# When the expert weights are loaded beside layer 0's attention: one at a time, and later ones from the feed-forward on

**Profile.** The page is one execution under the profiler, slowest core; times in us unless marked ns, Lnnn a source line. Parts: engine busy times, 40 slices in busy tenths (PEclk is TensorE's granted clock), DMA queues, the critical chain, the costliest instruction groups (busy, mean ns, idle before and its releaser), DMA issues.

```text
span 285.1 us, 8541 instructions; the slowest of 8 cores (280.2 to 285.1 us)
## 1 busy us (share of the span) xinstructions
PE 265.8 (93%) x3246; PEld 196.8 (69%) x3246; DVE 187.9 (66%) x604; ACT 162.8 (57%) x345; POOL 64.8 (23%) x163
## 2 busy tenths in 40 slices
PE   7895999899999998999999999999999997999993
PEld 3633765899887656999885545899845663644893
DVE  2697396776468993556889584578799924663223
ACT  2836678766666579324345748633547872462561
POOL 8163112215002018302211011405021102020200
PEclk9999799999999999999999999999999999999999
DMA  3059688986472820000257000000460000000000
GB/s 90 0 181 240 205 219 144 218 302 99 156 229 69 254 82 2 2 1 2 60 163 244 36 2 2 2 3 0 154 216 2 2 2 5 0 2 0 2 2 9
DMA packets 11527, 24.29 MB, mean 85 GB/s; under 512 B 2608, under 2 KB 6336, under 8 KB 11200
## 3 DMA queue, kind: packets, MB, share of 16 engines
q1 hardware_dynamic: 11200, 23.62, 30.1%
q10 hardware_dynamic: 288, 0.13, 0.2%
HBM read 21.32 MB, written 2.42 MB: 83 GB/s over the span
## 4 chain that ended last, share of the span: by engine, by line
PE 67%; DVE 14%; issue 8%; ACT 4%; POOL 3%; DMA 2%; SPq 1%; POOLq 0%; DVEq 0%; ACTq 0%
PE PS L1608 19%; PE PS L1619 12%; DVE NM L1199 10%; PE PS L1556 9%; PE PS L1536 5%; PE PS L1516 4%; PE PS L1533 3%; PE PS L1488 2%; PE PS L1418 2%; DMA M<-in_mask 2%; ACT PT L1006 2%; PE PS L1565 2%; PE PS L1462 1%; ACT KOPS L962 1%; PE PS L1578 1%
## 5 line engine op out<-in xcount | busy, mean ns | idle before, releaser
L1006 ACT ACTIVATE PT<-PS 128x1024 f32<-128x1024 f32 (+2 forms) x72 | 66.5, 948 | 18.5 <-PE PS L1536 14.9
L1199 DVE TENSOR_REDUCE NM<-PS 128x1 f32<-128x512 f32 (+1 forms) x96 | 55.7, 634 | 9.0 <-PE PS L1516 8.7
L1608 PE MATMUL PS<-XNT,W 128*128 128x128 f32 (+1 forms) x384 | 49.3, 276 | 0.2 <-ACT XNT L962 0.2
L1619 PE MATMUL PS<-W,H 128*128 128x128 f32 (+1 forms) x352 | 49.2, 279 | 0.0
L1608 PEld LDWEIGHTS PS<-XNT,W 128*128 128x128 f32 (+1 forms) x384 | 45.4, 187 | 1.2 <-issue 1.2
L1619 PEld LDWEIGHTS PS<-W,H 128*128 128x128 f32 (+1 forms) x352 | 43.6, 191 | 2.2 <-issue 1.5
L1556 PE MATMUL PS<-PT,V 128*32 128x128 f32 (+3 forms) x1088 | 36.4, 273 | 1.2 <-ACT PT L1006 0.9
L1418 PE MATMUL PS<-WARM 128*128 128x512 bf16 x116 | 34.7, 402 | 1.5 <-DVE WARM L1120 1.4
L1030 ACT ACTIVATE H<-PS,C 128x128 f32<-128x128 f32 x96 | 27.8, 370 | 12.5 <-PE PS L1608 6.3
L1556 PEld LDWEIGHTS PS<-PT,V 128*32 128x32 f32 x1088 | 27.2, 110 | 7.5 <-issue 2.7
L1035 ACT ACTIVATE HG<-PS 128x256 f32<-128x256 f32 x40 | 15.1, 384 | 29.3 <-PE PS L1608 25.7
(11 more groups left out here) (192 smaller groups left out, 333.8 us busy)
## 6 DMA issues: line engine op xcount, KB each, us to landing
W<-in_we SPq DMA_DIRECT2D x16, 512.0 KB, 4.6
W<-in_we SPq DMA_DIRECT2D x8, 544.0 KB, 4.4
W<-in_we SPq DMA_DIRECT2D x8, 384.0 KB, 4.2
k_rows<-KPARTS SPq DMA_DIRECT2D x6, 192.0 KB, 4.6
KOPS<-k_rows SPq DMA_DIRECT2D x6, 192.0 KB
WA<-in_wattn SPq DMA_DIRECT2D x4, 256.0 KB, 9.1
k_rows<-KPARTS SPq DMA_DIRECT2D x6, 128.0 KB, 4.4
KOPS<-k_rows SPq DMA_DIRECT2D x6, 128.0 KB
```

The source lines that it names most:

```text
L1006: act.activation(o, x, ACT.Exp, scale=SCALE).then_inc(*ends("exps"))
L1199: dve.tensor_reduce(m, x, AX.X, ALU.max).then_inc(*ends("maxima"))
L1608: ins = pe.matmul(o[0:z, tile(2 * i + j)], W[:, wslot(l, e), w:w + z], x, start=True, stop=True)
L1619: ins = pe.matmul(bank("y", l, t, e)[:, 0:P], H[0:z, v % 4, j, :], W[0:z, wslot(l, e), w:w + P], start=(c == 0), stop=(c == last_chunk(l)) ...
```

**Old kernel.**

- time before, median of 3 runs: 286.56 us (286.17 to 287.53)
- profiled execution, slowest core (core 1), span: 285.1 us
- spans of the 8 cores: 280.2 to 285.1 us
- TensorE (PE) busy: 265.8 us, 93%
- VectorE (DVE) busy: 187.9 us, 66%
- ScalarE (ACT) busy: 162.8 us, 57%
- moved by DMA: 24.29 MB, mean 85 GB/s

**Computes.**

```python
x = x + L0_xattn(_layernorm(x), ctx)          # q from x, k and v from ctx, softmax, Wo
x = x + L0_ffn(_layernorm(x))                 # top-2 gates over 8 experts; gelu(_ln(x) @ W1.T + B1) @ W2.T + B2
x = x + L1_xattn(ctx, _layernorm(x))          # keys seen in stairs (jj // 4 <= ii)
x = x + L1_ffn(_layernorm(x))                 # gelu(x @ w1) * (x @ v1) @ w2, top-2 of 8
x = x + L2_xattn(_layernorm(x), ctx, mask_keys, mask)   # masked keys
x = x + L2_ffn(_layernorm(x))                 # silu(x @ w_gate) * (x @ w_up) @ w_down, top-2 of 8
x = x + L3_xattn(_layernorm(x), ctx, ctx)
x = x + L3_ffn(_layernorm(x))                 # convolution, attention on itself, layer norm, 8 experts, layer norm
```

**Change tried.** Experts 1 to 3 are issued when the expert just ahead has landed; from expert 4 on it is again the one two ahead. Expert 8, the first of layer 1, also waits for the first up-projection of layer 0's feed-forward, and since SyncE keeps its order, so do those behind it. Layer 2's masks, the weights of the last attention (`wa4`) and of the convolution (`wconv`) wait for the same step instead of the first exponentials of layer 0's second tile. The masks are 256 KB, `wa4` 256 KB, `wconv` 192 KB.

```diff
 LATER = {**{name: ("scores", 0, 0, 0) for name in ("wa1", "wo0", "rows", "wrouter", "b2", "wa2")},
-         **{name: ("exps", 0, 1, 0) for name in ("mask2", "mask2T", "keep", "wa3", "wa4", "wconv")}}
+         **{name: ("exps", 0, 1, 0) for name in ("keep", "wa3")},
+         **{name: ("up", 0, 0, 0) for name in ("mask2", "mask2T", "wa4", "wconv")}}
...
-        add(("expert", i), ("expert", i - 2) if i >= 2 else None,
+        add(("expert", i), ("expert", i - (1 if i < 4 else 2)) if i else None,
             ("down", old // NE, 1, unit_of(old // NE, old % NE, last_chunk(old // NE))) if old >= 0 else None,
-            ("scores", 0, 0, 0) if i < 2 else None, us=0.5, lag=5.5)
+            ("scores", 0, 0, 0) if i < 2 else ("up", 0, 0, 0) if i == NE else None, us=0.5, lag=5.5)
...
                 if i < 2:
                     sp.wait_ge(*done("scores", 0, 0, 0))
-                else:
+                if 0 < i < 4:
+                    sp.wait_ge(*signals.weights((i - 1) // NE, (i - 1) % NE))
+                elif i:
                     sp.wait_ge(*signals.weights((i - 2) // NE, (i - 2) % NE))
+                if i == NE:
+                    sp.wait_ge(*done("up", 0, 0, 0))
                 if i >= SLOTS:
```

**Forecast.** TensorE was taken to bound the kernel through the feed-forwards. Gaps and clock summed to 4.4 us, capped at 3.2 by core 5: 286.56 - 3.2 = 283.4, plus 0.3 for remaining gaps, gave 283.7 us, range 281.8 to 286.9.

**Outcome.** Slower: a run takes 1.7% more time than it did.

The kernel after takes 292.44 us (median of 4 runs, 289.72 to 293.51) beside 287.04 us for the kernel before in the same comparison. The ratio is 1.0169, with a 95% interval of 1.0087 to 1.0251: slower by 1.7%.

What follows compares the result with a forecast made beforehand.

Steps and rivals of the forecast that it cites:

- two expert loads in flight make instructions late around 26 us: Layer 0's attention, slowest core: TensorE's 1.89 us gap at 26.63 was read as late instructions behind two expert loads.
- the clock falls as a consequence: Behind the first gap: granted clock 0.72 for 6 us, read as the gap's consequence and priced at 1.7 us.
- the change empties 47 to 52 us of 1.8 MB: Two experts of 544 KB, masks, `wa4` and `wconv` were to leave this stretch and load beside the feed-forward.
- the gap of 0.82 us: TensorE's second gap on the slowest core, at 50.72 us, counted as 0.82 us of the 4.4 us sum.
- the order of work on the engines stays nearly the same: Across the engines: no arithmetic goes away and nearly the same order of work was expected.
- eight experts loaded by about 40 us: Eight experts loaded between 15 and about 40 us, first used from 52 us on, so weights land well ahead.
- the moved traffic may stop TensorE in the feed-forward: Strongest slower case: a new 2 us gap and second clock drop in the feed-forward, 288.5 us; chance of slower overall 0.11.
- the gaps and the low clock cost the slowest core 4.4 us: Slowest core: 1.89 and 0.82 us for gaps and 1.7 for the clock, so 285.1 becomes 280.7.
- taking them away gains 3.2: At the kernel's end: at most 3.2 us gained, because core 5, whose clock never fell, already has 281.9.

Runs made afterwards that it cites:

- four variants: Kernel before with one-by-one loads only (1.0126), later loads only (0.9966) or SyncE's order alone (1.0132); kernel after planned two ahead (1.0026).
- the later loads alone: Kernel before with only expert 8, masks, `wa4` and `wconv` held for the feed-forward, experts 1 to 3 two in flight; ratio 0.9966.
- the one-by-one loads alone: Kernel before with only experts 1 to 3 loaded one by one, nothing held for the feed-forward; ratio 1.0126.

**Why the prediction was wrong.**

**The main cause.** The kernel is slower because expert loads changed their place in SyncE's fixed order of transfers, above all two of 512 KB, experts 5 and 6. With the order planned for one-by-one loads alone, and every wait as before, the kernel took 1.0132 times the time before (1.0075 to 1.0189); the change took 1.0169 (1.0087 to 1.0251); with the change's waits and experts 0 to 7 in their old places it took 1.0026 (0.9972 to 1.0079), no measurable loss. In the new place experts 5 and 6 are queued at 40 to 45 us among the key placements (the transfers that bring layer 1's keys from DRAM back to the chip), a few microseconds ahead of the moment at which TensorE needs its next block of instructions. From 43 to 47 us the DMA engines of the eight cores moved 131 to 178 GB/s in the kernel before, and 193 to 292 GB/s with the order alone. The block comes late, and TensorE stands still for 2.0 to 3.8 us before the router matmul (the first matmul of layer 0's gates), on six of eight cores; in the profiled execution before it was 0.8 and 1.2 us on two. That it is experts 5 and 6 out of all that moved is argued from the times and not shown alone: expert 7, whose place changed as well, was issued on the six cores either after the block had begun to move or at most 1.2 us ahead of it. Expert 1 moved too, behind six small loads; neither was put back by itself.

**How the gap is known to be instructions.** In the chain of waits the gap is named only "issue". With 24 weight loads and 24 matmuls put in at the start of TensorE's program, the gap moved from the router matmul to a place 24 matmuls earlier, on all eight cores. The page of the profile shows the fetches themselves, one packet of about 16 KB each (queue, kind: packets, MB, share):

```profile
q8 instruction: 27, 0.44, 0.7%
```

The Trainium skill, in "Runtime: NRT & Kernel Launch", section "Instruction fetch mechanics", says that each engine refills its instruction buffer in 16 KiB blocks of 256 instructions through a DMA queue of its own. The trace agrees: 27 packets of 16,384 bytes for TensorE's 3,246 weight loads, as many matmuls and their waits. The same section calls the cost of crossing a block mostly hidden; here the measurement decides, with up to 3.78 us in the kernel after and up to 4.66 in the kernel before with the order of its transfers alone changed.

**What the gap cost beyond itself.** The clock fell with it. Core 3 of the kernel after had no other disturbance (busy us of each engine, granted clock, DMA share, GB/s):

```profile
47.00:51.00 4.00, 0.26 (x2) 0.26 (x2) 0.15 (x1) 0.77 (x3) 0.00 (x0) 0.83 1.00 173
51.00:57.00 6.00, 6.00 (x31) 6.00 (x32) 3.60 (x18) 2.39 (x7) 1.67 (x1) 0.54 0.75 223
```

Core 7, without the gap, in the last of these stretches:

```profile
51.00:57.00 6.00, 6.00 (x52) 5.72 (x51) 4.82 (x17) 4.53 (x17) 1.09 (x2) 1.00 0.97 252
```

TensorE is busy in both, with 31 matmuls beside 52: 0.54 of full speed is close to the lower level of 1.2 GHz for nearly all of it, and TensorE had stood nearly idle for 4 us before. The spans differ by 286.9 - 280.6 = 6.3 us, of which 3.78 is the gap. The other 2.5 is put down to the clock, an estimate: at 0.54 the second stretch lacks (1 - 0.54) x 6.00 = 2.8 us of full speed.

**The steps, one by one.**

- That two expert loads in flight make instructions late around 26 us, and that the clock falls as a consequence. The first half fits the traces: gaps of 0.5 us or more there stood on three cores before (1.89, 1.07, 0.52) and on one after (0.80). The second half was too simple. The clock fell at 27 to 30 us on three cores before and on five after, and on four of those five there was no such gap. In the kernels with the same instruction blocks (before, after and four variants, 48 core traces) it fell on all 14 cores whose first expert was issued at 15.99 us or later, and on 3 of the other 34. That issue comes ahead of anything the change touches, so the count of five is put down to how the cores started and not to the change. This is a count and not an experiment: what makes a core start late, and why the clock falls there, was not tried.
- That the change empties 47 to 52 us of 1.8 MB (two experts, masks, `wa4`, `wconv`), so that the gap of 0.82 us there goes. This is the step that failed. It looked at which transfers got a new wait and not at where the planner would put the rest: experts 5 and 6 came in at 40 to 45 us and expert 7 at 46.7 to 51.8. On the slowest core the stretch from 48 us to the router matmul at 54.7 had a DMA share of 1.04 at 248 GB/s, where the slowest core before had 0.93 at 146 from 44 to 52, and the gap of 0.82 us became one of 3.29.
- That the order of work on the engines stays nearly the same, with eight experts loaded by about 40 us. True of the computing engines, whose orders did not change at all, and false of SyncE, where it mattered: the last three of the eight came after 39.9 us.
- That the moved traffic may stop TensorE in the feed-forward, with a second low clock and 288.5 us, named as the strongest way to a slower time. The form was right, a new gap and a low clock, but not the place, nor the traffic that made it, and the time was 292.44. Beside the feed-forward the traffic does no harm, as core 7 of the kernel after shows:

```profile
52.00:62.00 10.00, 10.00 (x87) 9.73 (x86) 7.63 (x32) 6.39 (x22) 3.20 (x5) 1.00 1.03 314
```

  TensorE is busy for all 10 us while the DMA engines are full at 314 GB/s. With the later loads alone the kernel took 0.9966 times the time before (0.9918 to 1.0014).
- That the gaps and the low clock cost the slowest core 4.4 us, and that taking them away gains 3.2. The gain was not there even where the loss was avoided (1.0026). The sum took the one execution in the profile for the rule. Gaps and low clocks strike different cores, and the slowest of eight sets the time: in the profiled execution of the kernel whose loss was avoided, the slowest core (284.8 us) had no gap before the router matmul but a clock of 0.53 from 100 to 107 us, and the next (284.3 us) a gap of 1.86 us. That removing one gap leaves another core at the end is argued from this.

**What stays open.** When TensorE's sequencer asks for a block is not in the trace, so how long each fetch was queued is not known, only that it was served at 44.3 us on one core and at 47.7 on another whose TensorE stood at the same place at 47.0 us. Whether the experts alone, without the key placements beside them, would delay it as much was not tried. The key placements alone go with smaller gaps: 0.82 to 1.86 us on four cores of the two kernels in which experts 0 to 7 kept their old places, with the last expert issued 8 us or more ahead of the packet.

**What to carry to other kernels.**

When waits named "issue" stand before TensorE in a program whose instructions are fetched in several blocks (here 27 of 16 KB), look at when its instruction packets move and what is queued ahead of them: bulk loads there cost more than beside long matmuls. Where a planner orders the transfers, a changed estimate moves other transfers than the one that was edited, so compare the issue order before reasoning about which stretch is emptied. And where the time is that of the slowest of eight cores, look at a gap on all of them before pricing its removal.

**What the runs showed of the hardware.**

- Gaps of TensorE named "issue" of up to 4.66 us came with a late 16 KB packet of instructions, and in the kernel after the gap could be moved along the program by 24 matmuls with 24 more instructions of each kind ahead of it.
- Matmuls resumed 1.5 to 1.8 us after the packet had landed, on all six cores hit in the kernel after.
- Two expert loads together with the key placements went with a late packet where they were queued 6.5 us or more ahead of the router matmul, and did no harm where they were queued under 5 us ahead (the kernel after); with the one-by-one loads alone a lead of 5.9 us was enough for a gap of 2.03 us.
- Full DMA engines at 314 GB/s beside the feed-forward's matmuls left TensorE busy for all of 10 us (core 7 of the kernel after).
- The lower clock came in the first attention on 14 of 14 cores with the first expert issued at 15.99 us or later, beside 3 of the 34 that issued it at 15.92 us or earlier; the cause is not known.
